# A decoder layer on one core: the norm ahead of the experts in row form, with batch statistics and logits straight from the residual

## The chip, the cores and the metric

One core of a Trainium2 chip runs the whole kernel. The metric is the device time of one execution in microseconds (us); the median of three runs counts. Five engines work at the same time and wait for each other on semaphores: TensorE (PE, matrix products into the accumulator memory PSUM, eight banks of 512 float32 columns on 128 partitions), VectorE (DVE), ScalarE (ACT, functions such as exp and ln), GpSimd (POOL, here elementwise work and the issue of gathers and scatters) and SyncE (SP, which issues the large loads).

## The reference, cut to what matters

One decoder layer on 2048 tokens of 256 features, in float32: a gated linear attention, a cross attention onto 1601 context rows, and a mixture of 16 experts, each behind a layer norm and added to the residual. The change is in what lies between the last two:

```
x = x + xattn(layernorm(x), ctx)                    # 16 heads, softmax over 1601 rows, then W_o, b_o
n = layernorm(x)                                    # (x - mean) / sqrt(var + eps)
logits = -sum((n - keys)**2) + n @ rw.T + rb        # 16 experts
top 4 of the logits, w = softmax of the four
x = x + sum of w * (gelu(n @ w1[e].T + b1[e]) @ w2[e].T + b2[e]) over the four
```

Since the distance to a key is n.n - 2 n.key + key.key, the logits are n @ (2 keys + rw) - n.n + rb - key.key.

## The kernel before

Activations lie transposed: `x_t` holds the residual as 128 partitions x 2 halves of the features x 2048 tokens. The tokens go in 4 blocks of 512 (`NB`, `BLK`).

The cross attention of one block is 52 steps (`GR`): 4 groups of 4 heads times 13 tiles of context rows (`KT`). In a step PE makes the scores of 4 heads (`scores`, L1598) into PSUM banks 0 to 5, in two halves; ACT turns each half into exponentials (L1323); and PE adds the weighted values of the step before into bank 6 (`weighted`, L1609). After each group DVE empties bank 6 (`sums`) and divides by the softmax's denominator (`heads`, with the reciprocal of L1359). The steps are written out in program order on every engine; each engine works strictly through its own list.

Bank 7 is the one bank left for all else. While block i is in its 52 steps, the rest of block i-1 is threaded in at fixed step numbers, on PE by the list of `n ==` in its `steps`: output projection (`output`, L1623, steps 6 and 9), after which DVE adds to the residual (`residual`, L1376); mean by a product with a matrix of 1/256 (`mean`, L1629, step 12); centring on DVE (`centred`), squares on POOL; variance (`variance`, L1635, step 20); ln and exp(-0.5 ..) of a whole 128 x 512 tile on ACT (`deviations`, L1305, L1307) since each token's value stands on every partition; the residual turned into rows of tokens by products with the identity in two halves (`residual_turned`, L1640, steps 22 and 25), copied out by DVE (L1390); normalising on DVE (`normalised`, L1395); the normalised tokens turned (`normalised_turned`, steps 33 and 35), copied out (L1402); the logits (`logits`, step 37), for each 128 tokens two products with `rt` = 2 keys + rw (L1666) and one with -1 that subtracts n.n (L1667). DVE then takes the top four (`best`), marks them (`choice`) and, with the counts from PE (`counts`, L1674, L1675, step 46), gives each of the 4 choices of each token a slot in its expert's region (`entries`, ending in L1469).

POOL runs a loop over the four blocks: copy of the residual, squares, DMA of the residual rows to `y_rows` (L1248), squares of the normalised tokens, DMA of the normalised rows to `xn_rows` (L1256), and 16 indirect DMAs of 128 entries each that scatter token number and weight to their slots (L1262).

After block 3 no attention is left, and the same steps run one after the other, all through bank 7. Then SP reads the slots back, POOL gathers the rows of one expert tile after another, and PE works through 79 tiles of 128 tokens (first layer L1747, second layer L1755), with the weights of an expert fetched two tiles ahead. At L245, in the first attention, POOL has the only TENSOR_SCALAR that it runs: 128 x 128 values spread into a padded tile.

Each engine's list is one function in the order SP, POOL, ACT, DVE, PE; the parts that the change touches follow.

## Time and profile before

| | before |
|---|---|
| runs (us) | 1444.9, 1445.47, 1444.0; median 1444.9 |
| profiled execution (us) | 1439.44, of which its span 1437.5 |
| PE, PEld (weight loads) busy | 1294.6, 855.1 |
| ACT, DVE, POOL busy | 692.2, 448.4, 393.4 |
| mean granted clock of TensorE | 0.949 of full speed |

The span begins with the first instruction and ends with the last; the execution's own time lies 1.9 us above it. The median of the three runs is 5.5 us above the profiled execution. "Busy" of PE is modelled, since its products overlap. In the timeline a row is one instruction, or a run of equal ones that follow each other; in brackets stands how long the engine had been idle before it and which instruction let it go on. PE's float32 products show as two records each in the timeline's counts where the list of instructions has one.

### The profile page before, as it was taken

The page shows a single profiled execution, that of the slowest core. Times are in us where ns is not written, and L with a number is a line of the kernel's source. Part 1 is how long each engine was busy: PE and PEld are TensorE (multiplying, and loading weights), DVE is VectorE, ACT ScalarE, POOL GpSimd, SP SyncE. Part 2 cuts the span into 40 slices and gives each one's busy share as a digit, 9 for nine tenths or more (in the row PEclk, how much of TensorE's full clock was granted, in tenths as well). Part 3 has the DMA queues.
Part 4 walks back from the last instruction along what each step waited for, and adds up shares of the span by engine and source line. Part 5 has one row for each costly group of instructions (what it writes and reads, how often), then busy time and mean ns, then how long its engine had stood idle before and what let it go on. Part 6 is the DMA issues. An engine that isn't in the chain of part 4 may idle for free.

```text
span 1437.5 us, 30064 instructions
## 1 busy us (share of the span) xinstructions
PE 1294.6 (90%) x10944; PEld 855.1 (59%) x10944; DVE 448.4 (31%) x812; ACT 692.2 (48%) x1246; POOL 393.4 (27%) x401
## 2 busy tenths in 40 slices
PE   6899998755999999999997349999999999999995
PEld 2365455321333343343342249999999999999995
DVE  2577776442132332332243501111111111111110
ACT  3524542324999998988894013333333333333331
POOL 2231340000000104104114433333333333343331
PEclk9999999977999999999998569999999999999998
DMA  6000000933000100100004047365722542436223
GB/s 222 18 2 19 19 13 11 114 74 104 15 22 13 38 27 13 36 30 13 2 31 177 29 141 273 83 208 150 260 66 36 182 122 36 122 68 212 36 34 76
DMA packets 46736, 113.15 MB, mean 79 GB/s; under 512 B 9185, under 2 KB 32305, under 8 KB 39329
## 3 DMA queue, kind: packets, MB, share of 16 engines
q1 hardware_dynamic: 28290, 87.05, 19.1%
q0 software_dynamic: 18368, 24.98, 9.0%
q8 instruction: 58, 0.95, 0.3%
q14 instruction: 20, 0.16, 0.0%
HBM read 204.50 MB, written 23.07 MB: 158 GB/s over the span
## 4 chain that ended last, share of the span: by engine, by line
PE 70%; POOL 1%; DVE 1%; issue 1%; ACT 1%; DMA 1%; POOLq 0%; DVEq 0%; ACTq 0%
PE psum L1747 20%; PE psum L1755 19%; PE psum L1609 13%; PE psum L1598 12%; PE psum L1623 1%; PE psum L1738 1%; POOL slot_rows L1262 1%; ACT pr L1323 1%; PE psum L1666 1%; PE psum L1640 1%; PE psum L1629 0%; PE psum L1635 0%; PE psum L1667 0%; DMA y_rows<-q_room,idx 0%; DVE rden L1359 0%
## 5 line engine op out<-in xcount | busy, mean ns | idle before, releaser
L1323 ACT ACTIVATE pr<-psum 128x1024 f32<-128x1024 f32 (+1 forms) x416 | 384.6, 1060 | 51.5 <-PE psum L1598 51.4
L1339 ACT ACTIVATE q_room<-psum,arena 128x128 f32<-128x128 f32 x632 | 180.7, 368 | 425.1 <-PE psum L1747 425.1
L1747 PEld LDWEIGHTS psum<-q_room,arena 128*128 128x128 f32 x2528 | 296.6, 193 | 5.8 <-DVE q_room L1556 1.0
L1747 PE MATMUL psum<-q_room,arena 128*128 128x128 f32 x2528 | 297.3, 276 | 1.2 <-DVE q_room L1556 1.2
L1755 PE MATMUL psum<-arena,q_room 128*128 128x256 f32 x1264 | 285.7, 379 | 0.0
L1755 PEld LDWEIGHTS psum<-arena,q_room 128*128 128x128 f32 x1264 | 234.1, 190 | 28.6
L1598 PE MATMUL psum<-q_room,arena 97*32 97x512 bf16 (+1 forms) x3264 | 223.0, 383 | 16.4 <-PEq L1004 16.4
L1609 PE MATMUL psum<-pr,v_pad 128*32 128x512 f32 (+1 forms) x1664 | 223.5, 604 | 2.4 <-ACT pr L1323 1.6
L1282 POOL DMA_INDIRECT y_rows<-q_room,idx x79 | 126.3, 1599 | 300.4 <-DVE q_room L1565 259.6
L1598 PEld LDWEIGHTS psum<-q_room,arena 97*32 97x32 bf16 (+1 forms) x3264 | 95.2, 97 | 178.3 <-issue 133.8
L1563 DVE TENSOR_TENSOR yb<-psum,arena 128x256 f32<-128x256 f32 x79 | 33.5, 425 | 251.9 <-PE psum L1755 251.9
L1556 DVE COPY q_room<-psum 128x256 f32<-128x256 f32 x79 | 33.6, 425 | 240.0 <-PE psum L1738 240.0
L1274 POOL DMA_INDIRECT q_room<-xn_rows,idx x79 | 79.0, 1001 | 63.5 <-POOL idx L1270 62.0
L1262 POOL DMA_INDIRECT slot_rows<-entry,slot_i x64 | 63.9, 999 | 108.8 <-DVE slot_i L1469 90.5
L1609 PEld LDWEIGHTS psum<-pr,v_pad 128*32 128x32 f32 (+1 forms) x1664 | 37.5, 108 | 77.6 <-ACT pr L1323 71.2
L1242 POOL COPY ctx_t<-x_t 128x1024 f32 x4 | 4.1, 1037 | 228.2 <-DVE x_t L1376 228.2
L1738 PE MATMUL psum<-const,q_room 128*128 128x128 f32 x158 | 30.4, 275 | 34.0 <-DMA q_room<-xn_rows,idx 34.0
L1270 POOL COPY idx<-slots 128x1 uint32 x79 | 57.9, 733 | 4.8 <-issue 4.8
L236 POOL TENSOR_TENSOR kf<-ek,rope 128x512 f32<-128x512 f32 x16 | 20.3, 1271 | 126.1 <-ACT ek L302 126.1
L1359 DVE RECIPROCAL rden<-rden 128x512 f32<-128x512 f32 x16 | 53.7, 3353 | 0.6
L1353 DVE COPY osb<-psum 128x512 f32<-128x512 f32 x16 | 11.1, 692 | 104.1 <-PE psum L1609 104.1
L463 DVE TENSOR_TENSOR am<-psum,const 128x1024 f32<-128x1024 f32 x32 | 37.7, 1219 | 9.5 <-PE psum L623 9.5
(216 smaller groups left out, 1070.2 us busy)
## 6 DMA issues: line engine op xcount, KB each, us to landing
arena<-in_f_w_dram SPq DMA_DIRECT2D x81, 1028.0 KB
arena<-in_f_w_dram SPq DMA_DIRECT2D x81, 1024.0 KB
q_room<-q_parts SPq DMA_DIRECT2D x96, 64.0 KB
arena<-k_parts SPq DMA_DIRECT2D x6, 800.5 KB
q_parts<-qp SPq DMA_DIRECT2D x12, 256.0 KB, 2.6
k_parts<-kp SPq DMA_DIRECT2D x12, 208.0 KB, 2.3
y_rows<-ctx_t POOLq DMA_DIRECT2D x4, 512.0 KB, 3.4
xn_rows<-ctx_t POOLq DMA_DIRECT2D x4, 512.0 KB, 3.3
```

The source lines that it names most:

```text
L1262: pool.indirect_dma_start(out=slot_rows, out_offset=bass.IndirectOffsetOnAxis(ap=slot_i[:, c, k:k + 1].bitcast(U32), axis=0), in_=entry[:, ...
L1270: pool.tensor_copy(idx[:, a:a + 1], slots[:, bass.ds(at, 1)].bitcast(U32)).then_inc(s_idx, 1)
L1274: pool.indirect_dma_start(out=xg[:, a % 4], out_offset=None, in_=xn_rows, in_offset=bass.IndirectOffsetOnAxis(ap=idx[:, a:a + 1], axis=0)) ...
L1282: pool.indirect_dma_start(out=y_rows, out_offset=bass.IndirectOffsetOnAxis(ap=idx[:, a:a + 1], axis=0), in_=yt[:, a % 2], in_offset=None, ...
L1323: act.activation(pr[0:rows, step % 3, 2 * e:2 * e + 2, :], psum[0:rows, b:b + 2, :], ACT.Exp).then_inc(s_ex, 1)
L1339: act.activation(hid[:, a, f, :], psum[:, 2 * a + b, (f % 4) * P:(f % 4 + 1) * P], ACT.Gelu, bias=w1[:, a, KD * F + f:KD * F + f + 1]).the ...
L1359: dve.reciprocal(rden[:], rden[:]).then_inc(s_rd, 1)
L1598: mm = pe.matmul(psum[r:r + part, 2 * (p % 3) + j, :], k_op[0:SHIFT + 1, h, kt * P + r:kt * P + r + part], q_op[0:SHIFT + 1, h, :], start= ...
L1609: mm = pe.matmul(psum[32 * j:32 * j + 32, 6, :], v_pad[0:rows, kt, 4 * g + j, :], pr[0:rows, (GR * i + n) % 3, j, :], start=kt == 0, stop= ...
L1738: mm = pe.transpose(psum[:, 6 + s % 2, k * P:(k + 1) * P], xg[:, s, k * P:(k + 1) * P], ident)
L1747: mm = pe.matmul(psum[:, 2 * a + b, (f % 4) * P:(f % 4 + 1) * P], w1[:, a, k * F + f * P:k * F + (f + 1) * P], xgt[:, a, k, :], start=k == ...
L1755: mm = pe.matmul(psum[:, 4 + a, 0:D], hid[:, a, f, :], w2[:, a, f, :], start=f == 0, stop=f == FF - 1)
```

## The change

Mean and variance are now taken from the turned residual rows, a token on a partition: DVE's BN_STATS and BN_AGGR give both (`statistics`), ACT makes the reciprocal deviation of four numbers per partition (`deviations`, 128 x 4 in place of 128 x 512), and POOL makes the normalised rows from the residual rows with one TENSOR_SCALAR per 128 tokens. The mean, the centring, the squares, the variance and the second turning are gone.

The logits are made from the residual itself: `rtc` is `rt` less the mean of its columns, so that x @ rtc = (x - mean) @ rt; DVE multiplies by the reciprocal deviation and subtracts n.n = 256 var rstd^2 (`best`). Two more products at step 5 of block 0 make the column means.

In blocks 0 to 2 all of this still uses bank 7; in the last block output halves, turned halves, logits and counts have banks 0 to 5 (`own_bank`), and there DVE takes the statistics from PSUM while ACT copies the rows out (`last_rows`); in the other blocks DVE copies them and takes the statistics from the copy. The step numbers on PE become 18 and 20 (turning), 23 (logits) and 37 (counts), on ACT 25 and 35, and DVE does `choice` right after `best`. POOL's loop is written out four times. The diff, without declarations and semaphore names:

```diff
+def own_bank(j, n):
+    return n if j == NB - 1 else 7
...
-    with pool.Fori(0, NB) as j:
-        rows = bass.ds(j * BLK, BLK)
-        pool.wait_ge(s_x2, KD * j + KD)
-        pool.tensor_copy(x2b, x_t[:, :, rows]).then_inc(s_x2b, 1)
-        pool.wait_ge(s_cent, j + 1)
-        pool.tensor_tensor(sq[:], cent[:], cent[:], ALU.mult).then_inc(s_pair, 1)
-        pool.wait_ge(s_pair, 2 * j + 1)
-        pool.tensor_tensor(sq[:, 0, :], sq[:, 0, :], sq[:, 1, :], ALU.add).then_inc(s_sq, 1)
+    for j in range(NB):
+        rows = slice(j * BLK, (j + 1) * BLK)
         pool.wait_ge(s_x2r, 2 * j + 2)
         pool.dma_start(y_rows[rows].rearrange("(t p) c -> p t c", p=P), x2r).then_inc(s_yout, 16)
-        pool.wait_ge(s_xn, j + 1)
-        pool.tensor_tensor(sq[:], xn[:], xn[:], ALU.mult).then_inc(s_pair, 1)
-        pool.wait_ge(s_pair, 2 * j + 2)
-        pool.tensor_tensor(sq[:, 0, :], sq[:, 0, :], sq[:, 1, :], ALU.add).then_inc(s_xsq, 1)
-        turned = pool.to_reg(2 * j + 2)
-        pool.wait_ge(s_pad, 16)
-        pool.wait_ge(s_xr, turned)
+        pool.wait_ge(s_rstd, j + 1)
+        if j > 0:
+            pool.wait_ge(s_xout, 16 * j)
+        for c in range(NC):
+            pool.tensor_scalar(xr[:, c], x2r[:, c], mv[:, c, 0:1], rs4[:, c:c + 1], ALU.subtract, ALU.mult).then_inc(s_xr, 1)
+        pool.wait_ge(s_xr, NC * j + NC)
         pool.dma_start(xn_rows[rows].rearrange("(t p) c -> p t c", p=P), xr).then_inc(s_xout, 16)
-        placed = pool.to_reg(7 * j + 7)
-        pool.wait_ge(s_pad, 16)
-        pool.wait_ge(s_slot, placed)
+        pool.wait_ge(s_slot, 7 * j + 7)
...
+    def last_rows(u):
+        if u == 0:
+            act.wait_ge(s_yout, 16 * (NB - 1))
+            act.wait_ge(s_xr, NC * (NB - 1))
+        act.wait_ge(s_bn, NC * (NB - 1) + 2 * u + 2)
+        act.activation(x2r[:, 2 * u:2 * u + 2], psum[:, 2 + u, :].rearrange("p (t n) -> p t n", t=2), ACT.Copy).then_inc(s_x2r, 1)
+
     def deviations(j):
-        act.wait_ge(s_var, j + 1)
-        act.activation(lnv[:], psum[:, 7, :], ACT.Ln, bias=eps_ln[:, 0:1]).then_inc(s_lnv, 1)
+        act.wait_ge(s_ag, NC * j + NC)
+        act.activation(ln4[:], mv[:, :, 1], ACT.Ln, bias=eps_ln[:, 0:1]).then_inc(s_lnv, 1)
         act.wait_ge(s_lnv, j + 1)
-        act.activation(rstd[:], lnv[:], ACT.Exp, scale=-0.5).then_inc(s_rstd, 1)
+        act.activation(rs4[:], ln4[:], ACT.Exp, scale=-0.5).then_inc(s_rstd, 1)
...
-            if n == 21 and not first:
+            if n == 25 and not first:
                 deviations(i - 1)
-            if n == 43 and not first:
+            if n == 35 and not first:
...
+    last_rows(0)
     deviations(NB - 1)
+    last_rows(1)
     weights(NB - 1)
...
-    def centred(j):
-        dve.wait_ge(s_mean, j + 1)
-        dve.wait_ge(s_x2, KD * j + KD)
-        dve.tensor_tensor(cent[:], x_t[:, :, bass.ds(j * BLK, BLK)], psum[:, 7:8, :].to_broadcast([P, KD, BLK]),
-                          ALU.subtract).then_inc(s_cent, 1)
+    def statistics(j, u, rows):
+        for c in range(2):
+            dve.bn_stats(bn[:, 2 * u + c, :], rows[:, c]).then_inc(s_bn, 1)
+        for c in range(2):
+            dve.wait_ge(s_bn, NC * j + 2 * u + c + 1)
+            dve.bn_aggr(mv[:, 2 * u + c, :], bn[:, 2 * u + c, :]).then_inc(s_ag, 1)
 
     def residual_rows(j):
         dve.wait_ge(s_zout, 32)
-        dve.wait_ge(s_yout, 16 * j)
+        if j > 0:
+            dve.wait_ge(s_yout, 16 * j)
+            dve.wait_ge(s_xr, NC * j)
         for u in range(2):
             dve.wait_ge(s_x2p, 2 * j + u + 1)
-            dve.tensor_copy(x2r[:, 2 * u:2 * u + 2], psum[:, 7, :].rearrange("p (t n) -> p t n", t=2)).then_inc(s_x2r, 1)
-
-    def normalised(j):
+            rows = psum[:, own_bank(j, 2 + u), :].rearrange("p (t n) -> p t n", t=2)
+            if j < NB - 1:
+                dve.tensor_copy(x2r[:, 2 * u:2 * u + 2], rows).then_inc(s_x2r, 1)
+                dve.wait_ge(s_x2r, 2 * j + u + 1)
+                rows = x2r[:, 2 * u:2 * u + 2]
+            statistics(j, u, rows)
+
+    def best(j):
         dve.wait_ge(s_rstd, j + 1)
-        dve.wait_ge(s_lps, j)
-        dve.tensor_tensor(xn[:], cent[:], rstd[:].unsqueeze(1).to_broadcast([P, KD, BLK]), ALU.mult).then_inc(s_xn, 1)
-
-    def normalised_rows(j):
-        dve.wait_ge(s_pad, 16)
-        dve.wait_ge(s_xout, 16 * j)
-        for u in range(2):
-            dve.wait_ge(s_xtp, 2 * j + u + 1)
-            dve.tensor_copy(xr[:, 2 * u:2 * u + 2], psum[:, 7, :].rearrange("p (t n) -> p t n", t=2)).then_inc(s_xr, 1)
-
-    def best(j):
-
+        dve.tensor_tensor(nsq[:], mv[:, :, 1], rs4[:], ALU.mult).then_inc(s_nsq, 1)
         dve.wait_ge(s_lps, j + 1)
-        dve.tensor_tensor(lg[:], psum[:, 7, 0:NC * EXP].rearrange("p (t e) -> p t e", t=NC),
-                          cst[:].unsqueeze(1).to_broadcast([P, NC, EXP]), ALU.add).then_inc(s_lg, 1)
+        dve.tensor_tensor(lg[:], psum[:, own_bank(j, 4), 0:NC * EXP].rearrange("p (t e) -> p t e", t=NC),
+                          rs4[:].unsqueeze(2).to_broadcast([P, NC, EXP]), ALU.mult).then_inc(s_lgc, 1)
+        dve.wait_ge(s_nsq, 2 * j + 1)
+        dve.scalar_tensor_tensor(out=nsq[:], in0=nsq[:], scalar=float(D), in1=rs4[:], op0=ALU.mult, op1=ALU.mult).then_inc(s_nsq, 1)
+        dve.wait_ge(s_nsq, 2 * j + 2)
+        dve.tensor_tensor(lgc[:], cst[:].unsqueeze(1).to_broadcast([P, NC, EXP]), nsq[:].unsqueeze(2).to_broadcast([P, NC, EXP]),
+                          ALU.subtract).then_inc(s_lgc, 1)
+        dve.wait_ge(s_lgc, 2 * j + 2)
+        dve.tensor_tensor(lg[:], lg[:], lgc[:], ALU.add).then_inc(s_lg, 1)
...
-        if not first:
-            centred(i - 1)
         sums(i, 0)
         heads(i, 0)
         if not first:
-            normalised(i - 1)
             residual_rows(i - 1)
         sums(i, 1)
         heads(i, 1)
         if not first:
-            normalised_rows(i - 1)
             best(i - 1)
+            choice(i - 1)
         sums(i, 2)
-        if not first:
-            choice(i - 1)
         heads(i, 2)
         if not first:
             entries(i - 1)
...
+    dve.tensor_tensor(rtc[:], rt[:], psum[:, 7, EXP:2 * EXP].unsqueeze(1).to_broadcast([P, KD, EXP]), ALU.subtract).then_inc(s_pre, 1)
...
-    centred(NB - 1)
     residual_rows(NB - 1)
-    normalised(NB - 1)
-    normalised_rows(NB - 1)
     best(NB - 1)
...
-            mm = pe.matmul(psum[:, 7, :], x_wo[:, u, t * P:(t + 1) * P], on[:, u, :], start=u == 0, stop=u == KD - 1)
+            mm = pe.matmul(psum[:, own_bank(i, t), :], x_wo[:, u, t * P:(t + 1) * P], on[:, u, :], start=u == 0, stop=u == KD - 1)
         mm.then_inc(s_wps, 1)
...
-    def mean(j):
+    def residual_turned(j, u):
         pe.wait_ge(s_x2, KD * j + KD)
-        for k in range(KD):
-            mm = pe.matmul(psum[:, 7, :], mean_w, x_t[:, k, bass.ds(j * BLK, BLK)], start=k == 0, stop=k == KD - 1)
-        mm.then_inc(s_mean, 1)
-
-    def variance(j, reader, read):
-        pe.wait_ge(reader, read)
-        pe.wait_ge(s_sq, j + 1)
-        pe.matmul(psum[:, 7, :], mean_w, sq[:, 0, :], start=True, stop=True).then_inc(s_var, 1)
-
-    def turned(j, u, src, done):
+        if u > 0 and j < NB - 1:
+            pe.wait_ge(s_x2r, 2 * j + 1)
         for c in range(2):
             for k in range(KD):
-                mm = pe.transpose(psum[:, 7, c * D + k * P:c * D + (k + 1) * P],
-                                  src[:, k, (2 * u + c) * P:(2 * u + c + 1) * P], ident)
-        mm.then_inc(done, 1)
-
-    def residual_turned(j, u, reader=s_lnv):
-        pe.wait_ge(s_x2b, j + 1)
-        if u == 0:
-            pe.wait_ge(reader, j + 1)
-        else:
-            pe.wait_ge(s_x2r, 2 * j + 1)
-        turned(j, u, x2b, s_x2p)
-
-    def normalised_turned(j, u):
-        pe.wait_ge(s_xn, j + 1)
-        if u == 0:
+                mm = pe.transpose(psum[:, own_bank(j, 2 + u), c * D + k * P:c * D + (k + 1) * P],
+                                  x_t[:, k, j * BLK + (2 * u + c) * P:j * BLK + (2 * u + c + 1) * P], ident)
+        mm.then_inc(s_x2p, 1)
+
+    def logits(j):
+        if j < NB - 1:
             pe.wait_ge(s_x2r, 2 * j + 2)
-        else:
-            pe.wait_ge(s_xr, 2 * j + 1)
-        turned(j, u, xn, s_xtp)
-
-    def logits(j):
-
-        pe.wait_ge(s_xr, 2 * j + 2)
-        pe.wait_ge(s_xsq, j + 1)
         for c in range(NC):
             for k in range(KD):
-                pe.matmul(psum[:, 7, c * EXP:(c + 1) * EXP], xn[:, k, c * P:(c + 1) * P], rt[:, k, :], start=k == 0, stop=False)
-            mm = pe.matmul(psum[:, 7, c * EXP:(c + 1) * EXP], sq[:, 0, c * P:(c + 1) * P], neg[:], start=False, stop=True)
+                mm = pe.matmul(psum[:, own_bank(j, 4), c * EXP:(c + 1) * EXP], x_t[:, k, j * BLK + c * P:j * BLK + (c + 1) * P], rtc[:, k, :],
+                               start=k == 0, stop=k == KD - 1)
         mm.then_inc(s_lps, 1)
...
-            elif n == 12:
-                mean(j)
+            elif n == 18:
+                residual_turned(j, 0)
             elif n == 20:
-                variance(j, s_cent, j + 1)
-            elif n == 22:
-                residual_turned(j, 0)
-            elif n == 25:
                 residual_turned(j, 1)
-            elif n == 33:
-                normalised_turned(j, 0)
-            elif n == 35:
-                normalised_turned(j, 1)
+            elif n == 23:
+                logits(j)
             elif n == 37:
-                logits(j)
-            elif n == 46:
                 counts(j)
...
-    mean(NB - 1)
-    residual_turned(NB - 1, 0, s_cent)
+    residual_turned(NB - 1, 0)
     residual_turned(NB - 1, 1)
-    variance(NB - 1, s_x2r, 2 * NB)
-    normalised_turned(NB - 1, 0)
-    normalised_turned(NB - 1, 1)
     logits(NB - 1)
     counts(NB - 1)
...
+    pe.wait_ge(s_x2r, 2 * NB)
```

How the instructions stand, at three places. PE, from the end of the last block's attention to the counts, before (`const` as first operand is the identity, as second the matrix of the mean; `ctx_t` holds the copy of the residual, `on` the attention's result; the pair L1666, L1667 comes four times):

```order
L1609 MATMUL psum<-pr,v_pad 32x512 x8
L1623 MATMUL psum<-on,x_wo 128x512 x4
L1629 MATMUL psum<-x_t,const 128x512 x2
L1640 MATMUL psum<-const,ctx_t 128x128 x8
L1635 MATMUL psum<-sq,const 128x512
L1640 MATMUL psum<-const,xn 128x128 x8
L1666 MATMUL psum<-rt,xn 128x16 x2
L1667 MATMUL psum<-neg,sq 128x16
```

and now:

```order
L1614 MATMUL psum<-pr,v_pad 32x512 x8
L1628 MATMUL psum<-on,x_wo 128x512 x4
L1637 MATMUL psum<-const,x_t 128x128 x8
L1646 MATMUL psum<-rtc,x_t 128x16 x8
L1654 MATMUL psum<-chosen,ones 128x64
L1655 MATMUL psum<-chosen,const 128x64
```

Of five products and turnings behind the output projection two remain, and they follow each other.

DVE, from the last residual addition to the search for the top four, before:

```order
L1376 SCALAR_TENSOR_TENSOR x_t<-psum,x_bo,x_t 128x512 x2
L1382 TENSOR_TENSOR cent<-x_t,psum 128x1024
L1390 COPY ctx_t<-psum 128x512 x2
L1395 TENSOR_TENSOR xn<-cent,rstd 128x1024
L1402 COPY ctx_t<-psum 128x512 x2
L1407 TENSOR_TENSOR lg<-psum,cst 128x64
L1413 MAX top<-lg 128x8 x4
L1418 MAX_INDEX tix<-top,lg 128x8 x4
```

and now (`bn` and `mv` are the statistics, `rs` the reciprocal deviation, `nsq` and `lgc` what is subtracted from the logits):

```order
L1385 SCALAR_TENSOR_TENSOR x_t<-psum,x_bo,x_t 128x512 x2
L1390 BN_STATS bn<-psum 128x6 x2
L1393 BN_AGGR mv<-bn 128x2 x2
L1390 BN_STATS bn<-psum 128x6 x2
L1393 BN_AGGR mv<-bn 128x2 x2
L1411 TENSOR_TENSOR nsq<-mv,rs 128x4
L1413 TENSOR_TENSOR lg<-psum,rs 128x64
L1416 SCALAR_TENSOR_TENSOR nsq<-nsq,rs 128x4
L1418 TENSOR_TENSOR lgc<-cst,nsq 128x64
L1421 TENSOR_TENSOR lg<-lg,lgc 128x64
L1426 MAX top<-lg 128x8 x4
```

The centring, the normalising and four copies out of PSUM are gone; eight short statistics instructions and four more small ones stand there.

POOL, one round of the loop before (the names `ctx_t` stand for three tiles kept in that room; ISA and REGISTER_ALU rows handle registers):

```order
L1242 COPY ctx_t<-x_t 128x1024
L1243 REGISTER_ALU
L1244 TENSOR_TENSOR sq<-cent 128x1024
L1245 REGISTER_ALU
L1246 TENSOR_TENSOR sq<-sq 128x512
L1248 ISA
L1248 DMA y_rows<-ctx_t 128x4x256
L1250 TENSOR_TENSOR sq<-xn 128x1024
L1252 TENSOR_TENSOR sq<-sq 128x512
L1256 DMA xn_rows<-ctx_t 128x4x256
L1257 ISA
L1262 DMA slot_rows<-entry,slot_i 32896x2 x16
```

and now, the last round and the start of what is behind it:

```order
L1251 DMA y_rows<-ctx_t 128x4x256
L1256 TENSOR_SCALAR ctx_t<-ctx_t,mv,rs 128x256 x4
L1258 DMA xn_rows<-ctx_t 128x4x256
L1262 DMA slot_rows<-entry,slot_i 32896x2 x16
L1269 TENSOR_LOAD place
```

The five elementwise instructions of a round on whole blocks are replaced by four on 128 tokens each, which now stand between the two DMAs.

## Rows read from the trace of the kernel before

**Rows 1.** The page's costliest groups: count | busy us, mean ns | idle before it, releaser.
```profile
L1323 ACT ACTIVATE pr<-psum 128x1024 f32<-128x1024 f32 (+1 forms) x416 | 384.6, 1060 | 51.5 <-PE psum L1598 51.4
...
L1359 DVE RECIPROCAL rden<-rden 128x512 f32<-128x512 f32 x16 | 53.7, 3353 | 0.6
...
L1747 PE MATMUL psum<-q_room,arena 128*128 128x128 f32 x2528 | 297.3, 276 | 1.2 <-DVE q_room L1556 1.2
```

**Rows 2.** Stretches: length, busy us (instructions) of PE, PEld, DVE, ACT, POOL; granted clock; DMA; GB/s.
```profile
630.00:640.00 10.00, 9.94 (x100) 5.56 (x103) 3.32 (x20) 5.90 (x7) 0.00 (x0) 0.83 0.17 50
...
670.00:750.00 80.00, 79.56 (x930) 29.57 (x924) 23.26 (x40) 69.52 (x77) 13.81 (x12) 1.00 0.04 15
...
786.00:793.00 7.00, 3.24 (x12) 1.51 (x12) 3.09 (x4) 0.00 (x0) 4.08 (x3) 0.99 0.00 0
```

**Rows 3.** Timeline of ACT in block 3: start, length in us; idle before it, releaser.
```profile
675.82 5.61 ACT L1323 ACTIVATE pr<-psum 128x1024 f32<-128x1024 f32 x6 [1.80 <-PE psum L1598]
...
690.62 14.80 ACT L1323 ACTIVATE pr<-psum 128x1024 f32<-128x1024 f32 x16 [1.83 <-PE psum L1598]
...
706.36 1.94 ACT L1323 ACTIVATE pr<-psum 128x1024 f32<-128x1024 f32 x2 [0.94 <-PE psum L1598]
...
708.18 0.69 ACT L1305 ACTIVATE lnv<-psum,eps_ln 128x512 f32<-128x512 f32 x1
...
709.45 7.38 ACT L1323 ACTIVATE pr<-psum 128x1024 f32<-128x1024 f32 x8
...
717.32 14.80 ACT L1323 ACTIVATE pr<-psum 128x1024 f32<-128x1024 f32 x16 [0.50 <-PE psum L1598]
...
743.26 11.10 ACT L1323 ACTIVATE pr<-psum 65x1024 f32<-65x1024 f32 x12 [2.66 <-PE psum L1598]
...
760.43 9.22 ACT L1323 ACTIVATE pr<-psum 128x1024 f32<-128x1024 f32 x10 [0.47 <-PE psum L1598]
```

**Rows 4.** Timeline of all engines from the last residual to the first expert matmul.
```profile
785.74 0.75 DVE L1376 SCALAR_TENSOR_TENSOR x_t<-psum,x_bo,x_t 128x512 f32<-128x512 f32 x1 [3.94 <-PE psum L1623]
...
789.93 0.63 PE L1640 MATMUL psum<-const,ctx_t 128*128 128x128 f32 x4 [1.40 <-DVE cent L1382]
...
790.70 0.69 DVE L1390 COPY ctx_t<-psum 128x512 f32<-128x512 f32 x1 [0.91 <-PE psum L1640]
...
793.57 0.84 POOL L1248 DMA_DIRECT2D y_rows<-ctx_t  x1 [0.47 <-issue]
...
807.29 0.23 DVE L1407 TENSOR_TENSOR lg<-psum,cst 128x64 f32<-128x64 f32 x1 [5.39 <-PE psum L1667]
...
815.42 1.03 POOL L1262 DMA_INDIRECT slot_rows<-entry,slot_i  x1 [12.08 <-DVE slot_i L1469]
...
846.53 5.92 PE L1747 MATMUL psum<-q_room,arena 128*128 128x128 f32 x32 [0.59 <-DVE q_room L1556]
```

**Rows 5.** Timeline of PE in block 3 where the router logits are made.
```profile
739.82 0.62 PE L1666 MATMUL psum<-rt,xn 128*128 128x16 f32 x4
...
740.29 0.38 PE L1667 MATMUL psum<-neg,sq 128*128 128x16 f32 x2
...
740.51 0.60 PE L1666 MATMUL psum<-rt,xn 128*128 128x16 f32 x4
```

**Rows 6.** Groups by form, whole span, of DVE and ACT (columns as in rows 1).
```profile
L1565 DVE TENSOR_SCALAR q_room<-yb,slots 128x256 f32<-128x256 f32 x79 | 27.9, 353 | 12.9 <-DVE yb L1563 12.9
...
L1556 DVE COPY q_room<-psum 128x256 f32<-128x256 f32 x79 | 33.6, 425 | 240.0 <-PE psum L1738 240.0
...
L1439 DVE RECIPROCAL wsum<-wsum 128x4 f32<-128x4 f32 x4 | 0.7, 178 | 0.1
...
L1452 DVE TENSOR_TENSOR pos<-pos,base 128x64 f32<-128x64 f32 x4 | 0.9, 224 | 0.1
...
L304 ACT ACTIVATE alp<-dmx 128x4 f32<-128x4 f32 x4 | 0.8, 194 | 0.0
```

**Rows 7.** Line 245 on POOL: shortest/median/longest ns, first and last start.
```profile
L245 POOL TENSOR_SCALAR v_hd<-v_pl x32: 292/459/1327, 49.7 to 206.9; 128x128 f32<-128x128 f32 x32
```

44 lines of the change are left out of this document (25 added, 19 removed).

## The prediction

> **What bounds the kernel now.** I read the page first, for who is busy in which phase; then a table of stretches for the granted clock; then ScalarE's (ACT's) timeline in one attention block for its idle gaps; then the timeline from the end of attention to the first expert matmul; and last TensorE's (PE's) timeline where the router logits are made.
>
> The page gives two phases that matter here [rows 1]. In the cross attention the exponentials of L1323 keep ACT busy for 384.6 us and leave it idle for 51.5 us, 51.4 of them waiting for the scores of L1598: ACT sets the pace, and it loses time where PE does something else. In the experts the first-layer matmuls stand idle for 1.2 us in all, so PE is the bound; the change leaves that phase as it is.
>
> In block 3 TensorE ran at its full 2.4 GHz and was busy for 79.56 of 80 us [rows 2]: the two engines are almost in balance, and whatever PE does beside scores and weighted sums reaches ACT as a gap. The gaps can be read one by one [rows 3]: 1.80 us before 675.82 (first half of the output projection; the second half is alike), 1.83 before 690.62 (mean), 0.94 before 706.36 (variance), 0.50 before 717.32 (a turned half; two more like it follow), 2.66 before 743.26 (logits), 0.47 before 760.43 (counts). One turned half has no gap: it fell beside ACT's own logarithm and exponential over 128x512, which hold ACT from 708.18 to 709.45, 1.27 us.
>
> Between the last attention step and the first expert tile there is nothing to hide work behind [rows 4]: the residual is ready at 785.74 + 0.75 = 786.49, the logits at 807.29 + 0.23 = 807.52, POOL (GpSimd) starts the 16 scatters at 815.42, when DVE's slots have come, and the first expert matmul runs at 846.53. The 21.03 us up to the logits are one chain in which PE, VectorE (DVE), POOL and ACT take turns.
>
> **The change, part by part.**
>
> *Blocks 1 to 3.* Removed per block: the gap of the mean (1.83), of the variance (0.94), two of the four turned halves, and a third of the logit matmuls. Six gaps and ACT's own pair come before to 2 x 1.80 + 1.83 + 0.94 + 3 x 0.50 + 2.66 + 0.47 + 1.27 = 12.27 us per block [rows 3]. Afterwards:
> - Two output halves, unchanged: 3.60. Counts: 0.47.
> - Two turned halves, now with no ACT work beside them: 2 x 0.50 = 1.00.
> - Logits: the next 128 tokens start 740.51 - 739.82 = 0.69 us later, of which the two matmuls with the matrix take 740.29 - 739.82 = 0.47 [rows 5]. Without the third one the four groups lose 4 x 0.22 = 0.88, so the gap is 2.66 - 0.88 = 1.78.
> - ACT's pair is now 128x4. L304, an exponential of that shape, took 0.194 [rows 6]: 0.40 for two.
>
> Sum 7.25, so 5.02 less per block and **15.1 us** in three. Bounds: if a turned half costs its whole 0.63 on PE [rows 4], the pair 0.8 and the logits' part only half of what I take, 4.0 per block, 12.0 in all. Upwards, stretch 630 to 640 was granted 0.83 of full speed [rows 2], so about a third of it ran at 1.2 GHz, and the narrow logit matmuls of block 2 lie there; should that go, up to 1.7 us more come back, 16.8 in all.
>
> *What covers the rest of it.* DVE's copies of the residual, its eight statistics instructions per block and its four more small ones in the routing step cost nothing: they stand between two sums, 13 steps apart. The 12 exponentials from 743.26 on show 11.10 us for six steps [rows 3], so some 24 us pass. The normalisation of the heads takes about 6 of them, a reciprocal of 3.35 [rows 1] and four operations of some 0.7 like the copy at 790.70 [rows 4]; the new work, at the prices below, takes under 5. Without that cover PE would stand at the next group's first weighted sum, or earlier at the second turned half or the logits, which wait for the copy; two steps, 3.7 us, lie between each. POOL's four normalising instructions and its two DMAs are followed by its scatters, which now start earlier because the counts moved from step 46 to 37; POOL is free long before the block ends. Nothing is queued behind the added wait for the statistics on ACT but the next exponentials, and the statistics are some four steps old by then.
>
> *Block 0.* Two more matmuls of 128x16 at step 5, like one pair of logits: **0.4 us** lost [rows 5]. One memset fewer and one small DVE subtraction more lie beside the scores.
>
> *The tail.* Up to 786.49 nothing changes: the second output half still waits for the first residual addition though it now has a bank of its own. Then, from the rows:
> - From the turned tiles' start to the first reader 790.70 - 789.93 = 0.77; the second half is turned beside the reader, and the logits run behind it, all at the high clock that stretch 786 to 793 had (0.99) [rows 2, 4].
> - Four BN_STATS on 128x256 in PSUM. No such row exists. Below: a DVE pass over 128x256 in SBUF, 0.353 (L1565); above: two passes from PSUM, 0.85. I take one pass from PSUM, 0.425 (L1556), which is nearest: it reads the same tile [rows 6]. 1.70.
> - Four BN_AGGR of six numbers. Between 0.178 (L1439, 128x4) and 0.425; I take 0.20, since the tile is tiny. 0.80.
> - ACT's pair: 0.39. ACT's copies of the rows to SBUF fit in its idle time; the first lies beside the second half's statistics, the second follows the exponential.
> - DVE: two ops on 128x4 at 0.178 and three on 128x64 at 0.224 (L1452) [rows 6]: 1.03 where one addition stood.
> - A dozen hand-overs, 0.6 as an estimate; 0.14 each, as from PE to DVE at 790.56, would be 1.7.
>
> The logits are ready at 786.49 + 0.77 + 1.70 + 0.80 + 0.39 + 1.03 + 0.6 = 791.78 instead of 807.52: **15.7 us** earlier, between 12.0 and 16.4 by the bounds. Top four, counts, slots, scatters and the first gather follow as before.
>
> *POOL in the tail* must be free when the slots come, by now 815.42 - 15.7 = 799.7. Its rows land when ACT's second copy ends, 790.5 + 0.69 = 791.2 (0.69 as L1305 [rows 3]); the first DMA issue takes 0.47 + 0.84 [rows 4], the second about as much. That leaves (799.7 - 791.2 - 2.6) / 4 = 1.5 us for each of the four TENSOR_SCALAR of 128x256. The only POOL row of that operation, L245, is half that size and took 0.292 to 1.327, median 0.459 [rows 7]. Twice the median, 0.92, still fits; twice the longest, 2.65, does not. I cost it at nothing.
>
> The spread of L245, over four to one for one shape, shows that POOL's elementwise time can't be counted on. The Trainium skill (GPSIMD Engine Reference, § 4.1 Engine selection) speaks against this step: elementwise work belongs on VectorE, and § 8 adds that the two share their SBUF interfaces. By that rule DVE would do the four, 4 x 0.353 = 1.4 us in its own chain, and the sum would be 1415.9; as long as POOL waits for the slots anyway, the trace favours POOL.
>
> **Sum.** 15.1 - 0.4 + 15.7 = 30.4 us. The profiled execution took 1439.44, so 1409.0 by its own time. The runs shown have a median of 1444.9, 5.5 above it; carried over, the forecast is **1414.5 us**.
>
> **Rivals.**
> - *POOL holds the scatters* (0.09). Each normalising instruction takes over 1.5 us, for instance because DVE's instructions run beside it; at 2.65 the scatters start 4 x 1.15 = 4.6 us later: 1419. For it: the longest of L245. Against: its median.
> - *Half of the blocks' share stays away* (0.09). The copy that PE waits for at steps 20 and 23 comes late because the statistics of the first half stand before it on DVE; this decides from about 3.7 us per half on, and stalls of 1.2 us at both would leave half: 1422. Against: at the prices above one half needs 0.69 + 0.85 + 0.40, about 2 us.
> - *More comes back* (0.07): the slow stretch of block 2 disappears and the statistics are cheap: 1412.
> - *Slower* (0.03): TensorE's clock. PE is busy for 99% of a block [rows 2], so a microsecond at 1.2 GHz loses half a microsecond. Should the new place of the narrow matmuls bring the low level for a third of the 330 us of blocks 1 to 3, 55 us are lost: 1469. It decides from 67 us at the low level on, where the 30.4 gained and 2.9 more are gone. For it: stretch 630 to 640. Against: there are a third fewer of those matmuls now.
> - *The tail's gain is swallowed* (0.02), no change: the expert phase would have to start no earlier because of something else, such as its first weights. Against: the stretch from 786 to 793 shows no DMA traffic [rows 2], so what was asked for before it had landed, long before the first expert tile.
>
> **How the numbers follow.** My forecast has 0.70; its bounds taken all together (12.0 to 16.8 and 12.0 to 16.4, less 0.4) give 1412 to 1421, which holds the POOL rival and the larger gain too. Two us below for the distance between profile and runs, which need not be 5.5 again, make it 1410 to 1421. Left out are the half share, the slow clock and the swallowed gain with 0.14, and a little of the others. A measurement of this kernel can tell about 0.2%, 2.9 us, from no change; all cases but the last two are faster by more: 0.95 faster, 0.02 same, 0.03 slower.
>
> **What would show it.** In ACT's timeline of block 3: no gap of 1.8 us for a mean and none of 0.94 for a variance, two of 0.5, one of about 1.8 for the logits; the first output halves of two neighbouring blocks some 5 us closer. In the tail: logits about 5.3 us behind the residual, BN_STATS near 0.43, POOL's last TENSOR_SCALAR over before the last slot conversion, scatters about 13 us after the residual. I am wrong if PE stands idle at the second turned half or the logits in a block, if POOL's scatters start more than 1 us after the slots, or if the first expert matmul is less than 25 us earlier in the trace.

## The result, and the profile after

| | before | changed |
|---|---|---|
| runs (us) | 1444.9, 1445.47, 1444.0, 1441.25; median 1444.45 | 1403.96, 1405.21, 1405.63, 1406.57; median 1405.42 |
| ratio | | 0.9733, 95% interval 0.9715 to 0.9751 |
| profiled execution, span | 1439.44, 1437.5 | 1403.96, 1402.2 |

Faster by 39.0 us. The forecast was 1414.5 with a range of 1410 to 1421: the sign was right, the size was not, and the time lies 4.6 us below the range. Of the miss of 9.1 us, 5.0 are in the profiled execution (1409.0 summed, 1403.96 measured) and 4.0 in the step from profile to runs: the median of the changed kernel lies 1.5 us above its profile, not 5.5.

The two groups of the page that set the pace, after the change:

```profile
L1330 ACT ACTIVATE pr<-psum 128x1024 f32<-128x1024 f32 (+1 forms) x416 | 383.4, 1073 | 39.5 <-PE psum L1603 39.4
...
L1717 PE MATMUL psum<-q_room,arena 128*128 128x128 f32 x2528 | 297.2, 276 | 1.2 <-DVE q_room L1561 1.2
```

Against [rows 1], ACT's wait for scores fell from 51.4 to 39.4 us; the experts are as they were. ACT's timeline in block 1, from its first exponential after the first output half to the same place in block 2 (the view ends there, so the last row shows only the first of its run of six):

```profile
458.62 5.61 ACT L1330 ACTIVATE pr<-psum 128x1024 f32<-128x1024 f32 x6 [1.80 <-PE psum L1603]
466.02 16.58 ACT L1330 ACTIVATE pr<-psum 128x1024 f32<-128x1024 f32 x18 [1.80 <-PE psum L1603]
483.06 3.77 ACT L1330 ACTIVATE pr<-psum 128x1024 f32<-128x1024 f32 x4 [0.47 <-PE psum L1603]
487.31 5.61 ACT L1330 ACTIVATE pr<-psum 128x1024 f32<-128x1024 f32 x6 [0.47 <-PE psum L1603]
494.68 3.75 ACT L1330 ACTIVATE pr<-psum 128x1024 f32<-128x1024 f32 x4 [1.77 <-PE psum L1603]
498.31 0.30 ACT L1312 ACTIVATE ln<-mv,eps_ln 128x4 f32<-128x4 f32 x1
498.65 0.20 ACT L1314 ACTIVATE rs<-ln 128x4 f32<-128x4 f32 x1
498.76 18.41 ACT L1330 ACTIVATE pr<-psum 128x1024 f32<-128x1024 f32 x20
516.92 0.34 ACT L1318 ACTIVATE wx<-wx 128x16 f32<-128x16 f32 x1
517.03 3.90 ACT L1330 ACTIVATE pr<-psum 128x1024 f32<-128x1024 f32 x4
521.40 38.49 ACT L1330 ACTIVATE pr<-psum 65x1024 f32<-65x1024 f32 x42 [0.46 <-PE psum L1603]
561.69 1.03 ACT L1330 ACTIVATE pr<-psum 128x1024 f32<-128x1024 f32 x1 [1.80 <-PE psum L1603]
```

In the kernel before, the same place in blocks 1 and 2:

```profile
457.32 5.61 ACT L1323 ACTIVATE pr<-psum 128x1024 f32<-128x1024 f32 x6 [1.80 <-PE psum L1598]
...
565.78 5.61 ACT L1323 ACTIVATE pr<-psum 128x1024 f32<-128x1024 f32 x6 [1.80 <-PE psum L1598]
```

Set beside [rows 3]: the gaps of 1.83 (mean) and 0.94 (variance) are gone; two output halves of 1.80, two turned halves of 0.47, the logits with 1.77, the counts with 0.46 and the pair of 0.45 are left, 7.22 us where 7.25 was forecast. And yet the block is 561.69 - 458.62 = 103.07 us long and was 108.46 (457.32 to 565.78), 5.39 less instead of 5.02. The last two rows of the changed kernel's timeline tell why: the first exponential of a run takes 1.03 us, but 42 in a run 38.49, (38.49 - 1.03) / 41 = 0.914 for each further one. Neighbours overlap, so an interruption costs 0.12 us more than the gap that it shows. By the same view ACT waited nine times for scores in block 1 before, and now waits six times: three broken overlaps fewer, 0.36 us. The Trainium skill has the effect (ScalarE: Activation LUTs, What ACT_TABLE_LOAD costs): activations that follow each other overlap by about 93 ns. These rows show the overlap too, with 116 ns.

The tail, from the last residual addition to the logits: DVE, ACT and PE in order of time.

```profile
767.48 0.75 DVE L1385 SCALAR_TENSOR_TENSOR x_t<-psum,x_bo,x_t 128x512 f32<-128x512 f32 x1 [2.14 <-PE psum L1628]
768.29 1.09 PE L1637 MATMUL psum<-const,x_t 128*128 128x128 f32 x8 [0.84 <-DVE x_t L1385]
769.08 0.77 DVE L1390 BATCH_NORM_STATS2 bn<-psum 128x6 f32<-128x256 f32 x2 [0.85 <-PE psum L1637]
769.22 1.86 PE L1646 MATMUL psum<-rtc,x_t 128*128 128x16 f32 x16
769.76 0.30 DVE L1393 BATCH_NORM_AGGREGATE mv<-bn 128x2 f32<-128x6 f32 x2
...
770.62 0.30 DVE L1393 BATCH_NORM_AGGREGATE mv<-bn 128x2 f32<-128x6 f32 x2
770.96 0.30 ACT L1312 ACTIVATE ln<-mv,eps_ln 128x4 f32<-128x4 f32 x1 [0.40 <-DVE mv L1393]
...
771.52 0.16 DVE L1411 TENSOR_TENSOR nsq<-mv,rs 128x4 f32<-128x4 f32 x1 [0.60 <-ACT rs L1314]
...
772.18 0.22 DVE L1421 TENSOR_TENSOR lg<-lg,lgc 128x64 f32<-128x64 f32 x1
```

The residual is ready at 767.48 + 0.75 = 768.23, the logits at 772.40: 4.17 us, against 21.03 [rows 4] and 5.29 forecast. POOL's part of it:

```profile
L1256 POOL TENSOR_SCALAR ctx_t<-ctx_t,mv,rs 128x256 f32<-128x256 f32 x4 | 4.8, 1214 | 0.0
L1262 POOL DMA_INDIRECT slot_rows<-entry,slot_i x2 | 3.0, 1494 | 1.4 <-DVE slot_i L1482 1.1 <-issue 0.3
```

Each normalising instruction took 1.21 us, under the limit of 1.5 that the prediction gave, and POOL stood idle for 1.1 us until the slots came. The spread of L245 [rows 7] did not come with it: all 16 took between 1.208 and 1.228 us.

The whole span by stages, from the timelines (us). The last three columns are runs of the next section: a repeat of the changed kernel (r2), and both kernels with TensorE kept at work ahead of the last output projection (r7, r6).

| stage | before | changed | changed, r2 | before, r7 | changed, r6 |
|---|---|---|---|---|---|
| start to first scores | 345.82 | 345.13 | 347.02 | 347.43 | 347.75 |
| block 0, to the end of the first residual addition | 111.70 | 113.68 | 112.30 | 111.75 | 112.17 |
| blocks 1 and 2 together | 218.49 | 206.14 | 206.14 | 218.51 | 206.13 |
| to the start of the last copy of bank 6 | 94.82 | 89.41 | 89.41 | 94.82 | 89.40 |
| to the residual | 15.66 | 13.87 | 15.66 | 12.08 | 12.07 |
| to the logits | 21.03 | 4.17 | 6.50 | 21.03 | 4.19 |
| to the first expert product | 39.01 | 39.33 | 39.07 | 39.13 | 39.23 |
| experts, to the end | 590.97 | 590.47 | 591.10 | 591.25 | 590.66 |

Two stages repeat to 0.03 us in all columns of a kernel: 12.36 less in blocks 1 and 2, 5.41 behind them. From residual to logits it is 16.86 less where TensorE's clock is high, but only 14.53 in r2. The others differ by one or two us between runs of one kernel.

### The profile page after: what moved, and what is told of

It reads as the page before. It is cut to its first block, busy times and chain, and to the rows that moved or that the text cites. A ratio compares the mean times of both kernels' runs of the same rounds, so it can differ in the third digit from the quotient of the medians.

```text
span 1402.2 us, 29848 instructions
## 1 busy us (share of the span) xinstructions
PE 1267.3 (90%) x10860; PEld 841.3 (60%) x10860; DVE 441.8 (32%) x842; ACT 688.7 (49%) x1248; POOL 383.9 (27%) x397
## 4 chain that ended last, share of the span: by engine, by line
PE 67%; ACT 2%; issue 2%; DVE 1%; POOL 1%; DMA 1%; POOLq 0%; DVEq 0%; ACTq 0%
PE psum L1717 20%; PE psum L1725 19%; PE psum L1614 13%; PE psum L1603 12%; ACT pr L1330 2%; PE psum L1708 1%; PE psum L1628 1%; POOL slot_rows L1262 1%; PE psum L1646 0%; PE psum L1637 0%; DMA y_rows<-q_room,idx 0%; DVE rden L1368 0%; DMA q_room<-xn_rows,idx 0%; DMA slots<-slot_rows 0%; DMA slot_rows<-entry,slot_i 0%
## 5 line engine op out<-in xcount | busy, mean ns | idle before, releaser
L1330 ACT ACTIVATE pr<-psum 128x1024 f32<-128x1024 f32 (+1 forms) x416 | 383.4, 1073 | 39.5 <-PE psum L1603 39.4
L1251 POOL DMA_DIRECT2D y_rows<-ctx_t x4 | 3.5, 866 | 318.0 <-DVE ctx_t L1404 306.5
L1708 PE MATMUL psum<-const,q_room 128*128 128x128 f32 x158 | 30.4, 275 | 34.2 <-DMA q_room<-xn_rows,idx 34.2
```

Of the source, the lines that this page charges most:

```text
L1330: act.activation(pr[0:rows, step % 3, 2 * e:2 * e + 2, :], psum[0:rows, b:b + 2, :], ACT.Exp).then_inc(s_ex, 1)
L1708: mm = pe.transpose(psum[:, 6 + s % 2, k * P:(k + 1) * P], xg[:, s, k * P:(k + 1) * P], ident)
```

## The experiments

**Is it chance from run to run?** First both kernels unchanged. r1 (before):

> The kernel before, unchanged, profiled once more. Two theories of why the sum missed by some 4 us when it was carried from the profiled execution (1439.44) to the runs (median 1444.9). Theory A, chance: the profiled execution shown was a quick one; a new profiled execution lies near the runs, 1442 to 1446, and its trace shows the extra time in stretches of the attention blocks where TensorE is granted less than full speed, more of them than the one at 630 to 640. Theory B, constant: profiled executions of this kernel are always some 5 us quicker than its runs; the new one is again at 1439 to 1440 with one such stretch.

Measured: median 1440.19 (12 runs, 1439.28 to 1446.58), profile 1439.28. The runs of the kernel before that stood beside it had a median of 1444.46 (17 runs, 1439.77 to 1446.09). Of these 29 executions of one program, 14 took up to 1441.23 us, with a mean granted clock of 0.949 or 0.950, and 13 took 1444.22 or more, with 0.945 to 0.948; in the later groups of runs the values between are filled as well (12 of 27). Both profiles that I have of it fell at 1439.3 to 1439.4, at the fast end. So the new profile lies where theory B put it, with one slow stretch, but 5 us are no fixed distance either: the twelve runs beside it have a median only 0.9 above it. Note the size of this: two sets of runs of the same program differ by 4.3 us in the median, with an interval of the ratio (0.997 to 0.9996) that leaves out 1. A difference of up to some 4 us between medians is no evidence by itself here, and what follows rests on the traces. r2 (changed):

> The changed kernel, unchanged, profiled once more. In its trace the second half of the last output projection ran at the full clock (1.95 us), in the trace before at the low one (3.77 us). Theory A, chance: after the idle stretch before it TensorE's clock rises some 4 to 9 us after the first product, whatever the kernel, so in a new trace either half may be the slow one: second half 1.9 to 3.8 us. Theory B, the change: the second half takes 1.95 us again, and the span up to the residual is again 15.66 - 13.87 = 1.8 us shorter than in the kernel before. Time: 1403 to 1407 by either.

Measured: 1407.75 (1407.38 to 1409.12), profile 1409.00, ratio 0.975 [0.9738, 0.9763]: above the 1403 to 1407 that was expected by either theory, and the second half took 3.75 us, so theory A. In blocks 1 to 3 the trace is like the first one (third column of the table); block 0 took 1.38 us less, and behind the attention it differs. PE from the output projection to the logits in r2:

```profile
761.28 3.78 PE L1628 MATMUL psum<-on,x_wo 128*128 128x512 f32 x4 [6.47 <-DVE on L1380]
765.99 3.75 PE L1628 MATMUL psum<-on,x_wo 128*128 128x512 f32 x4 [0.94 <-DVE x_t L1385]
770.59 1.97 PE L1637 MATMUL psum<-const,x_t 128*128 128x128 f32 x8 [0.84 <-DVE x_t L1385]
772.35 3.43 PE L1646 MATMUL psum<-rtc,x_t 128*128 128x16 f32 x16
```

and the granted clock there (columns as in [rows 2]), in r2:

```profile
766.00:770.00 4.00, 3.74 (x4) 1.13 (x4) 0.22 (x1) 0.00 (x0) 0.00 (x0) 0.50 0.79 336
770.00:774.00 4.00, 3.41 (x17) 3.42 (x17) 2.37 (x9) 0.88 (x2) 0.00 (x0) 0.50 0.02 4
```

and in the first profile of the changed kernel:

```profile
764.00:768.00 4.00, 2.50 (x5) 0.68 (x4) 1.27 (x2) 0.00 (x0) 0.00 (x0) 0.90 1.02 434
768.00:772.00 4.00, 2.79 (x24) 2.69 (x24) 2.52 (x13) 1.59 (x4) 0.00 (x0) 0.95 0.14 53
```

While DVE divides by the denominator, PE waits 6.5 us and the clock falls to 1.2 GHz. It rose again 4.0 us after the first output product in the changed kernel's first profile, 8.8 us after it in the kernel before, and in r2 not at all up to the end of the logits, 14.5 us after it. That is worth 1.8 us in the second output half (3.75 or 1.95) and 2.3 us in turning and logits.

**Do six banks and two engines matter in the tail?** r3:

```diff
 def own_bank(j, n):
-    return n if j == NB - 1 else 7
+    return 7
...
-    last_rows(0)
     deviations(NB - 1)
-    last_rows(1)
...
-            if j < NB - 1:
+            if True:
                 dve.tensor_copy(x2r[:, 2 * u:2 * u + 2], rows).then_inc(s_x2r, 1)
...
-        if u > 0 and j < NB - 1:
+        if u > 0:
             pe.wait_ge(s_x2r, 2 * j + 1)
...
-        if j < NB - 1:
+        if True:
             pe.wait_ge(s_x2r, 2 * j + 2)
```

> The changed kernel with the last block treated as the others: all in bank 7, DVE copies each turned half and takes the statistics from the copy, the second half and the logits wait for the copies. If the tail's chain is priced as in the prediction, the two copies (2 x 0.69) come into DVE's chain and the second turned half waits for the first copy: the logits come 1.5 to 2.5 us later, time +1.5 to +2.5 us. Rival: the banks are what shortened the tail, and most of the 16.9 us of the tail goes with them, +5 us or more. Third: POOL gets its rows earlier, and as it had only 1.1 us to spare before the scatters, nothing more is seen than +1.5.

Measured: 1409.79 (1407.62 to 1410.8), 2.0 above r2. In its trace the residual is ready at 770.79 and the logits at 778.13, 7.34 us where the changed kernel needs 4.17. About 1.4 of it are the two copies in DVE's chain (0.69 and 0.66); behind them the logits wait for the second copy, and by then the clock had fallen to 0.50: they took 3.32 us, and 1.86 in the first profile of the changed kernel. So the banks and ACT's copies are worth 3.2 us by the trace, of which some 1.5 hang on the clock; against r2, which met the low clock too, the stretch is only 0.8 longer. The runs, with 2.0, lie in the expected 1.5 to 2.5 but can't tell it from chance.

**Is a gap in ACT's timeline the price of a product on PE?** r4 puts the two products of the mean back into step 12 of blocks 1 to 3; nobody reads them.

```diff
+            elif n == 12:
+                pe.wait_ge(s_x2, KD * j + KD)
+                for k in range(KD):
+                    pe.matmul(psum[:, 7, :], mean_w, x_t[:, k, j * BLK:(j + 1) * BLK], start=k == 0, stop=k == KD - 1)
```

> The changed kernel with the two products of the mean put back at step 12 of blocks 1 to 3, read by nobody. If ACT and TensorE are in balance, as the sum assumed, each block shows a gap of 1.8 us on ACT again and the time is 5.0 to 5.6 us longer. Rival: the removed products were largely covered by slack, and the blocks became shorter for another reason (the small logarithm and exponential on ACT): +0 to +2 us.

Measured: 1413.54 (1407.93 to 1414.68), 5.8 above r2. In ACT's timeline the gap is back in each block, for instance

```profile
476.79 11.13 ACT L1330 ACTIVATE pr<-psum 128x1024 f32<-128x1024 f32 x12 [1.83 <-PE psum L1603]
```

and blocks 1 and 2 are 105.02 us long: 1.95 more, not 1.83, and three times that is the 5.8, a little above the expected 5.6. The 0.12 is the overlap again. PE and ACT are in balance, as argued, and the price of an interruption is its gap plus 0.12.

**What is left with the clock held?** The next four ran together; r5 is the changed kernel again.

> The changed kernel unchanged, as the yardstick of this group. Theory A (what TensorE's granted clock does in the tail is chance, the same program takes both courses): its median falls between the 1403.96 of the first profile and the 1409.00 of the repeat, and the second output half takes either 1.95 or 3.75 us. Theory B (the repeat was a different chip, and the time is fixed by the chip): it is 1404 or 1409 throughout.

Measured: 1407.2 (1407.03 to 1407.33), ratio 0.9754 [0.974, 0.9768]; the kernel before had 1442.6. The second output half took 1.96 us this time, yet block 0 took 113.72 us, and the first scores came at 348.38. So it went as theory A said, and the time in the middle is a sum of two or three such chances. But r1 to r4 ran on one chip and r5 to r8 on another, and the five runs of r5 lie within 0.3 us, so for one program chip and chance are not told apart. For chance speaks that on r2's chip the second half took 1.96 us in r3 and 3.75 in r4, in kernels that are alike there. r6 gives PE something to do in the pause:

```diff
     weighted(NB - 1, GR - 1)
+    for n in range(6):
+        pe.matmul(psum[:, 5, :], mean_w, x_t[:, 0, 0:BLK], start=True, stop=True)
     output(NB - 1, 0)
```

> The changed kernel with six products of 128x512 that nobody reads, into a bank that is free by then, put between the last weighted values and the last output projection: TensorE has nothing to do there for 6.5 us and its granted clock falls from 1.00 to 0.50. Theory A (the clock is the chance in the tail): both output halves take 1.95 us and the turned halves and logits run at 1.00; against the repeat of the changed kernel 1.8 + 1.8 + 2.3 = 5.9 us less (about 1402), against its first profile 1.8 us less. Rival (the clock falls whatever is done there, or the tail's time is set by something else): no difference, or up to 6 us more if the six products run at the low clock and delay the projection.

Measured: 1403.37 (1402.2 to 1406.36), 3.8 below r5. PE's timeline:

```profile
755.31 5.42 PE L1698 MATMUL psum<-x_t,const 128*128 128x512 f32 x12
761.86 1.98 PE L1628 MATMUL psum<-on,x_wo 128*128 128x512 f32 x4 [1.13 <-DVE on L1380]
764.78 1.96 PE L1628 MATMUL psum<-on,x_wo 128*128 128x512 f32 x4 [0.94 <-DVE x_t L1385]
```

Both halves run at 2.4 GHz, the way to the residual is 12.07 us, 3.6 less than in r2, and from there to the logits 4.19, 2.3 less: the 5.9 expected. Against r5, beside which it ran, the products give only 1.8 us, in the first output half (r5: 13.86 to the residual, 4.18 to the logits); the rest of the 3.8 is in stages that they don't touch, 1.55 in block 0 and 0.63 ahead of the first scores. r7 does the same to the kernel before:

> The kernel before with the same six products that nobody reads in the same place. With the clock held in both, what is left between this one and the warmed changed kernel is the change itself. Theory A: the two output halves go from 3.77 to 1.95 us each, so this kernel is 3.6 us faster than before (up to 6 if the later turned tokens and logits also run at 1.00), and the gap to the warmed changed kernel is 30 to 34 us. Theory B (the change itself gave the 39 us of the first comparison, more than the forecast's 30.4): the gap is 37 us or more.

Measured: 1438.24 (12 runs, 1436.01 to 1440.93), ratio to before 0.9972 [0.9961, 0.9984], 4.4 us; the way to the residual went from 15.66 to 12.08, the 3.6 expected:

```profile
778.92 1.98 PE L1623 MATMUL psum<-on,x_wo 128*128 128x512 f32 x4 [1.13 <-DVE on L1371]
781.84 1.96 PE L1623 MATMUL psum<-on,x_wo 128*128 128x512 f32 x4 [0.94 <-DVE x_t L1376]
```

The gap between r7 and r6 is 34.9 us, between the two theories' numbers, and the table's last two columns say what it consists of: 12.38 + 5.42 in the blocks, 16.84 from residual to logits, 0.42 lost in block 0, the rest below 0.7 each; 34.4 by the spans. With the clock held in this place the change is worth 34 us: more than the 30.4 summed, less than the 39.0 of the first comparison. Whether it also changes how soon the clock rises where it isn't held, is not settled by this: the second output half took 1.95 or 1.96 us in five of the seven traces of the changed kernel and its variants without the six products (the first, r3, r5, r10, r11; not r2 and r4), and in none of the three of the kernel before (3.75 twice, 3.65 in r9).

**The stretch at the low clock in block 2.** Blocks 1 and 2 together lost 12.36, not 2 x 5.39: block 2 was 110.04 us long before (565.78 to 675.82) and 1.58 longer than block 1, with the granted clock at 0.83 in stretch 630 to 640 [rows 2]. ACT waits longer at the logits there, 3.12 us instead of the 2.66 of block 3 [rows 3], and once more for 0.98 behind them:

```profile
633.69 1.93 ACT L1323 ACTIVATE pr<-psum 65x1024 f32<-65x1024 f32 x2 [3.12 <-PE psum L1598]
636.60 9.30 ACT L1323 ACTIVATE pr<-psum 128x1024 f32<-128x1024 f32 x10 [0.98 <-PE psum L1598]
```

The traces of before, r1 and r7 have it, those of the changed kernel (the first, r2, r5, r6) don't. r9 takes the third logit product out of the kernel before, r10 puts one into the changed kernel:

```diff
-                pe.matmul(psum[:, 7, c * EXP:(c + 1) * EXP], xn[:, k, c * P:(c + 1) * P], rt[:, k, :], start=k == 0, stop=False)
-            mm = pe.matmul(psum[:, 7, c * EXP:(c + 1) * EXP], sq[:, 0, c * P:(c + 1) * P], neg[:], start=False, stop=True)
+                mm = pe.matmul(psum[:, 7, c * EXP:(c + 1) * EXP], xn[:, k, c * P:(c + 1) * P], rt[:, k, :], start=k == 0, stop=k == KD - 1)
```

```diff
+            if j < NB - 1:
+                mm = pe.matmul(psum[:, 7, 256 + c * EXP:256 + (c + 1) * EXP], x_t[:, 0, j * BLK + c * P:j * BLK + (c + 1) * P], rtc[:, 0, :],
+                               start=True, stop=True)
```

> The kernel before without the third product of the router logits (the one with -1 that subtracts n.n): a number that is the same for all 16 experts of a token is then not subtracted, so the logits differ from the reference's by it, the choice and the weights don't. Expected: ScalarE's gap for the logits goes from 2.66 to 1.78 us in each of blocks 1 to 3 (2.6 us), and in the tail four products of 0.43 us go (1.7). Theory A (the stretch of lower clock from 630 to 640 us, which is in every trace of the kernel before and in none of the changed one, comes from the narrow logit products): it is gone here and block 2 is as long as block 1, 107.6 us, another 1.6 us less: 5.9 us in all. Theory B (it hangs on something else that the change took out, such as the mean, the variance or the second turning): block 2 stays 1.6 us longer than block 1, and the whole gains 4.3 us.

Measured: 1434.83 (1433.04 to 1437.73), ratio 0.994 [0.9923, 0.9958], 8.1 us. Stretch 630 to 640 of its trace:

```profile
630.00:640.00 10.00, 9.96 (x120) 4.88 (x116) 4.82 (x21) 8.24 (x10) 0.00 (x0) 1.00 0.26 90
```

The clock stays at 1.00, and blocks 1 and 2 are 107.55 and 107.57 us long: theory A. By the trace 0.91 + 2.47 + 0.90 are gone from the three blocks and 1.70 from the tail, 6.0 of the 5.9 expected; the runs show 8.1 with an interval that begins at 6.

> The changed kernel with a third product of 128x16 per 128 tokens put back into the logits of blocks 1 to 3 (read by nobody). Expected: the gap for the logits goes from 1.77 to 2.66 us, each block from 103.07 to 103.95 us, 2.6 us in all. Theory A (the narrow products bring the lower clock in block 2): a stretch below 1.00 appears and block 2 is 1.6 us longer than block 1, 4.2 us in all. Theory B: the three blocks stay alike, 2.6 us.

Measured: 1410.43 (1408.0 to 1414.06), 3.2 above r5 and above r11 of its own group. Block 1 is 103.96 us long (0.89 more), block 2 105.54, 1.58 longer. The stretches of the logits in blocks 2 and 3:

```profile
600.00:610.00 10.00, 9.70 (x112) 3.20 (x107) 2.91 (x4) 8.01 (x11) 3.64 (x4) 0.83 0.14 41
...
700.00:710.00 10.00, 10.00 (x97) 4.98 (x93) 0.00 (x0) 6.09 (x7) 0.00 (x0) 0.83 0.09 36
```

So the third narrow product brings the low level, in block 2 and here in block 3 too (91.66 us in the table's line behind blocks 1 and 2, 2.25 more), 5.6 us by the trace, more than either theory had; the change got rid of it along with the product. With a spread of 6 us the runs of r10 alone would not have told the theories apart. Why block 1 is spared stays open.

**POOL or VectorE for the normalised rows?** r11 moves the four instructions of the last block to DVE, behind the logits:

```diff
-    for c in range(NC):
+    for c in range(NC if j < NB - 1 else 0):
         pool.tensor_scalar(xr[:, c], x2r[:, c], mv[:, c, 0:1], rs4[:, c:c + 1], ALU.subtract, ALU.mult).then_inc(s_xr, 1)
...
+    if j == NB - 1:
+        dve.wait_ge(s_x2r, 2 * NB)
+        dve.wait_ge(s_xout, 16 * (NB - 1))
+        for c in range(NC):
+            dve.tensor_scalar(xr[:, c], x2r[:, c], mv[:, c, 0:1], rs4[:, c:c + 1], ALU.subtract, ALU.mult).then_inc(s_xr, 1)
```

> The changed kernel with the four instructions that make the normalised rows of the last block on VectorE, right after the logits, in place of POOL (0.353 us each by the row used in the prediction). My theory (POOL has the time, since it waits 1.10 us for the slots in the end, and its 1.21 us each cost nothing): the scatters start 1.4 us later with respect to the logits. Rival (by the Trainium skill's rule, GPSIMD Engine Reference, section 4.1, such work belongs on VectorE, and POOL's running beside it slows VectorE): scatters no later, or earlier.

Measured: 1407.28 (1405.23 to 1410.96), which the runs can't tell from the unchanged kernel. In the first profile of the changed kernel:

```profile
773.94 0.50 DVE L1438 TENSOR_TENSOR oh<-tif,const 128x256 f32<-128x256 f32 x1
...
778.27 0.85 POOL L1258 DMA_DIRECT2D xn_rows<-ctx_t  x1 [0.30 <-POOL ctx_t L1256]
778.61 0.48 DVE L1473 CAST slot_i<-slot 128x16 int32<-128x16 f32 x1
```

and in r11:

```profile
778.75 0.42 DVE L1443 TENSOR_TENSOR oh<-tif,const 128x256 f32<-128x256 f32 x1
783.34 0.17 DVE L1478 CAST slot_i<-slot 128x16 int32<-128x16 f32 x1
784.63 1.01 POOL L1262 DMA_INDIRECT slot_rows<-entry,slot_i  x1 [5.89 <-DVE slot_i L1487]
```

By the trace the four take 1.49 us on DVE and lengthen its chain by 1.22, since they overlap their neighbours. POOL's first scatter comes 784.63 - 775.96 = 8.67 us behind the logits, where it was 7.82. That is 0.85 later, not 1.4: besides the overlap, DVE's conversion of the slots takes 0.17 us instead of 0.48 and its marking of the choices 0.42 instead of 0.50. The marking had POOL's TENSOR_SCALAR beside it; the conversion came by the trace after the last of them had ended (777.97), while POOL issued the DMA of the rows. The Trainium skill (GPSIMD Engine Reference, § 8 Key points) says that the two engines share their SBUF interfaces, and names instructions with two inputs from SBUF among those that suffer; the marking is one and agrees here, though in r3 it took 0.43 us beside the same work of POOL. Why the conversion, with one input, was slow is not shown. The skill's advice in § 4.1 to use VectorE holds for the instruction alone (0.37 us against 1.21), but by the trace not for this chain, in which POOL has the time.

**A version that beats both.** r8 is r6 with two things more: the second output half doesn't wait for the first addition, and 13 products that nobody reads stand between the counts and the first expert tile.

```diff
     if t > 0:
-        pe.wait_ge(s_x2, KD * i + t)
+        if i < NB - 1:
+            pe.wait_ge(s_x2, KD * i + t)
...
+    for gate, count, times in ((s_etile, 18, 8), (s_scat, 16 * TT * TOPK, 3), (l_slots, 16, 2)):
+        pe.wait_ge(gate, count)
+        for n in range(times):
+            pe.matmul(psum[:, 5, :], mean_w, x_t[:, 0, 0:BLK], start=True, stop=True)
```

> The changed kernel with three things: the six products; the second output half of the last block no longer waits for the first residual addition (it has a bank of its own); and 13 more products that nobody reads between the counts and the first expert tile, in three groups (after the table of tiles, after the last scatter, after the slots are read back), so that TensorE does not stand idle for 34 us. Expected against the warmed kernel: 0.9 us less from the wait (addition 0.75 and hand-over 0.14), 2.3 us less from the first expert tile (5.86 to 3.83 us, turning 0.66 to 0.38), about 1399. Rival: the products run at the low clock and are late, 2 to 5 us more than the warmed kernel.

Measured: 1399.25 (1397.52 to 1402.86), ratio 0.9707 [0.9689, 0.9726], 4.1 below r6 and 8.0 below the changed kernel of the same group. PE's timeline:

```profile
761.38 3.70 PE L1629 MATMUL psum<-on,x_wo 128*128 128x512 f32 x8 [1.13 <-DVE on L1380]
...
808.16 0.41 PE L1711 MATMUL psum<-const,q_room 128*128 128x128 f32 x2 [1.07 <-DMA q_room<-xn_rows,idx]
809.16 3.84 PE L1720 MATMUL psum<-q_room,arena 128*128 128x128 f32 x32 [0.58 <-DVE q_room L1561]
```

The way to the residual is 10.90 us (12.07 in r6; 0.9 less was expected, 1.17 came), the first expert tile takes 3.84 us (5.93). r12 adds ten such products ahead of the cross attention:

```diff
+    for n in range(10):
+        pe.matmul(psum[:, 1, :], mean_w, x_t[:, 0, 0:BLK], start=True, stop=True)
```

> The kernel of r8 with ten more products that nobody reads, after the last product ahead of the cross attention, where TensorE stands idle for 16.5 us and its clock falls to 0.50. Theory A (the clock that is found at the start of the cross attention is the other chance in the time: from the first scores to the first half of block 0's output it is 112.2 us in some traces and 113.7 in others, with the clock rising 4 to 7 us after the first scores): this stretch becomes 109 to 111 us, so 1 to 3 us less than r8, and with less spread. Rival (the ten products end some 8 us before the scores begin, the clock falls again): 112.2 to 113.7 as before; or they are late by up to 3 us.

Measured: 1399.21 (1397.99 to 1401.59), no difference, and block 0 took 113.70 us. The rival holds:

```profile
331.35 8.85 PE L1003 MATMUL psum<-x_t,const 128*128 128x512 f32 x20
347.88 3.60 PE L1605 MATMUL psum<-q_room,arena 97*32 97x512 bf16 x32 [7.68 <-PEq L1006]
```

The ten ran at the high level, were over at 340.2, and after 7.68 us without work the scores began at 1.2 GHz.

## Why the prediction was right, and where it was wrong

The mechanism was right: the gaps that were to go are gone, and the chain of the tail is the one that was priced. The time lies below the range because three steps of the sum failed: the 5.5 us carried over from profile to runs (4.0 of the 9.1), the sum over the gaps in blocks 1 to 3 (2.7 too small), and the terms of the tail (1.1 too large). Some 1.2 us more are the clock ahead of the residual (1.8) less smaller differences of both signs. Both sums of the change itself came out above the upper bounds that the prediction gave them, 17.77 against 16.8 and 16.86 against 16.4.

- *The sum against the runs.* The 5.5 us between profile and median were carried over as if they belonged to the kernel. They don't: the profile of the kernel before was one of its fastest executions, that of the changed kernel too, but there the others lie only 1.5 above. In r2 the median lies 1.25 below the profile, in r5 0.13. The 2 us that the range left for this were too few. In the later groups the changed kernel had 1407.2 and 1407.75, so its first four runs were partly luck; but these too lie below the range.
- *Blocks 1 to 3*, 15.1 forecast, 12.36 + 5.41 = 17.77 measured, to 0.03 the same in every trace of the table. The reading of the gaps was right to 0.03 us per block. Two things were missing. The sum of gaps left out that interruptions break the overlap of neighbouring exponentials: 0.37 per block, 1.1 us in three (r4 shows it alone). And the low clock in block 2 was kept out of the sum, as an upper bound and as a rival of 0.07, though its row and the narrow products stood beside each other; r9 and r10 show that the products bring it, and it is gone: 1.6 us.
- *The tail to the logits*, 15.7 forecast, 16.86 measured at the high clock. The terms were too large. Statistics: 769.08 to 770.92, 1.84 us against 1.70 + 0.80; BN_STATS took 0.415 as forecast (0.425), but two of them in a row 0.77, and BN_AGGR 0.15 in place of 0.20. The hand-overs to and from ACT were 0.04 and 0.03 us, where a dozen of 0.05 were forecast.
- *Two bounds* don't follow from their terms: the lower one of a block comes to 3.9 us (11.8 in three, not 12.0), the upper one of the tail to 16.1 with the prices shown. Neither would have brought the time into the range.
- *"Up to 786.49 nothing changes."* Not true of the first profile: 13.87 instead of 15.66 us, 1.8 us. The table shows both numbers for the one program (first profile and r2), so the change doesn't fix it; that it changes the odds is not excluded (five of seven traces against none of three). What failed is to take the clock of one trace as fixed, though the trace before showed it changing there: the second output half at 1.2 GHz (3.75 us), stretch 786 to 793 at 0.99 [rows 2].
- *Block 0*, 0.4 us forecast as lost, and 0.42 by r6 against r7. In the first pair it was 1.98, since the clock came later there; the slow course is 1.5 us longer and was taken by both kernels (113.28 in r9, 113.7 in r3, r4, r5, r11 and r12).
- *What covers the rest* held: no gap at the second turned half or the logits, no wait for the statistics on ACT, POOL idle at the slots.
- *Experts and the way to them* did not move by more than 0.5 us.

Shown, then: 34 us for the change itself where the clock is held (stage by stage, and r6 against r7), made up of the 30.4 summed, 2.7 of missing terms in the blocks and 1.1 in the tail. The other 5 us of the first comparison lie in the clock ahead of the residual (1.8) and in the spread of the runs; no trace shows a fixed cause for them, so for the 39.0 they count as luck. Why the clock rises after 4 or after 9 us was not settled.

## What to carry to other kernels

Where one engine's instructions overlap their neighbours in a run, price an interruption as its gap plus the overlap that it breaks. Take the time of a stretch from two traces before you build on it when TensorE stands idle ahead of it, and give the distance between a profile and the median its own width. An idle pause of TensorE ahead of a serial chain can be filled with products that nobody reads, if the work follows soon: after 1.1 us in r6 the clock was still high, after 7.7 us in r12 it was not.

## What was not expected of the hardware

- After 6.5 us without work, TensorE's clock returned to 2.4 GHz 3.6 to 4.1 us after the first output product (first profile, r3, r5, r10, r11), or 8.1 to 8.9 us after it (before, r1, r4, r9), or (r2) not in the 14.5 us up to the end of the logits, in kernels that are alike in this place.
- Half as many products of 128x16 again, twelve instead of eight, cost 0.89 us in a block, and 1.58 us more where they brought the clock down to 0.83 over 10 us.
- POOL's TENSOR_SCALAR over 128x256 took 1.21 us, 3.3 times DVE's 0.37, in all of its 16 uses. Beside POOL's work some of DVE's instructions took longer, a marking of 128x256 0.50 instead of 0.42 us, a conversion of 128x16 0.48 instead of 0.17.
